# Two 3x3 convolutions of a residual stage, computed by a two-output three-tap scheme along the row

## The edit

`conv_pair` is written anew. An image is worked in 4 blocks of 14 rows (`NRB = 4`, 784 outputs). Along the row two neighbouring outputs are computed from four input columns by four products in place of six: VectorE forms the four differences and sums ("points") of the columns for the block's 16 rows, the three taps of each weight row become four weights (`split_points`, once), and the outputs are sums and differences of the four products. Each product is 3 rows x 3 matmuls of 392 columns, so a block is 36 matmuls and the stage 64 blocks (`NQ`). Products take 4 banks for a block, two blocks in turn. ScalarE rounds the points (hi), GpSimd forms the lo part, in two halves each. The loops over images are unrolled.

```diff
+RB = 14
+NRB = H // RB
+TW = W // 2
+PROD = RB * TW
+VROWS = RB + 2
+VLEN = VROWS * TW
+POINTS = (0, 3, 1, 2)
+SLOT = {j: i for i, j in enumerate(POINTS)}
+ORDER = (1, 2, 0, 3)
+def split_points(dve, raw, tmp, u_hi, u_lo, done, d0):
...
+    dve.tensor_tensor(even, w[:, :, 0, :], w[:, :, 2, :], ALU.add).then_inc(done, 1)
...
+    dve.tensor_scalar(even, even, 0.5, None, ALU.mult).then_inc(done, 1)
...
+    for e, half in enumerate((0.5, -0.5)):
+        dve.scalar_tensor_tensor(both[:, :, e, :], w[:, :, 1, :], half, even, ALU.mult, ALU.add).then_inc(done, 1)
+    dve.tensor_copy(hi[:, :, 0:2, :], w[:, :, 0:3:2, :]).then_inc(done, 1)
...
+    dve.tensor_copy(hi[:, :, 2:4, :], both).then_inc(done, 1)
...
 def conv_pair(nc, mk, a, X, bank, A, Bb, gn_tensor, gn_vector, gn_scalar, xblk, passed, s_gd, out):
+    NQ = 2 * NRB * B
...
+        pts = sb("points", [C, 4, VLEN])
+        v = sb("v_ring", [C, 3, 2, 4, VLEN], F32R)
+        y = sb("y_ring", [C, 2, PART])
...
             @block.gpsimd
...
+                def lo(q):
+                    for h in range(2):
+                        pool.wait_ge(s_hi, 2 * q + h + 1)
+                        pool.tensor_tensor(halves(v[:, q % 3, 1], h), halves(pts, h),
+                                           halves(v[:, q % 3, 0], h).bitcast(F32), ALU.subtract).then_inc(s_lo, 1)
...
             @block.scalar
...
+                def hi(q):
+                    if q >= 3:
+                        act.wait_ge(s_m, 4 * (q - 2))
+                    for h in range(2):
+                        act.wait_ge(s_pt, 2 * q + h + 1)
+                        act.activation(halves(v[:, q % 3, 0], h), halves(pts, h), ACT.Copy).then_inc(s_hi, 1)
+                def first(q):
+                    act.wait_ge(s_m, 4 * q + 1)
...
+                    act.activation(yp[q % 2][:, :, 1], bank[4 * (q % 2) + 1][:, 0:PROD], ACT.Copy).then_inc(s_s1, 1)
+                def finish(q):
+                    n, i, b = block_of(q)
+                    act.wait_ge(s_e, 4 * q + 4)
+                    if i:
+                        act.activation(y[:, q % 2], y[:, q % 2], ACT.Identity, bias=tb[:, n:n + 1], scale=sv[:, 1:2])\
+                            .then_inc(s_sc, 1)
+                    else:
...
+                        act.activation(mid[:, 1 + b * RB:1 + (b + 1) * RB, 1:1 + W],
...
+                for q in range(NQ):
...
+                    if q:
+                        finish(q - 1)
+                    if q + 2 < NQ:
+                        hi(q + 2)
+                    first(q)
+                    if 3 <= r < 3 + NRB and n + 1 < B:
+                        z_block(n + 1, r - 3)
...
             @block.vector
...
+                def points(q):
...
+                    dve.wait_ge(ready, n * NRB + min(b + 1, NRB - 1) + 1)
...
+                    if q:
+                        dve.wait_ge(s_lo, 2 * q - 1)
+                    dve.tensor_tensor(t[SLOT[0]], d[0], d[2], ALU.subtract)
+                    dve.tensor_tensor(t[SLOT[3]], d[1], d[3], ALU.subtract).then_inc(s_pt, 1)
+                    if q:
+                        dve.wait_ge(s_lo, 2 * q)
+                    dve.tensor_tensor(t[SLOT[1]], d[1], d[2], ALU.add)
+                    dve.tensor_tensor(t[SLOT[2]], d[2], d[1], ALU.subtract).then_inc(s_pt, 1)
+                def outputs(q):
...
+                    dve.wait_ge(s_s1, q + 1)
+                    dve.wait_ge(s_m, 4 * q + 2)
+                    dve.tensor_tensor(e, ps[2], o_, ALU.add).then_inc(s_e, 1)
+                    dve.scalar_tensor_tensor(o_, ps[2], -1.0, o_, ALU.mult, ALU.add).then_inc(s_e, 1)
+                    dve.wait_ge(s_m, 4 * q + 3)
+                    dve.wait_ge(s_e, 4 * q + 1)
+                    dve.tensor_tensor(e, ps[0], e, ALU.add).then_inc(s_e, 1)
+                def last_output(q):
+                    o_ = yp[q % 2][:, :, 1]
+                    dve.wait_ge(s_m, 4 * q + 4)
+                    dve.wait_ge(s_e, 4 * q + 3)
+                    dve.scalar_tensor_tensor(o_, bank[4 * (q % 2) + 3][:, 0:PROD], -1.0, o_, ALU.mult, ALU.add)\
+                        .then_inc(s_e, 1)
+                def add_x(q):
...
+                    dve.scalar_tensor_tensor(y[:, q % 2], xrows(n, b), A[:, n:n + 1], y[:, q % 2], ALU.mult, ALU.add)\
+                        .then_inc(s_f, 1)
...
+                    dve.scalar_tensor_tensor(xrows(n, b), y[:, q % 2], 0.0, xrows(n, b), ALU.max, ALU.add).then_inc(s_f, 1)
+                split_points(dve, raw[0], pts[:].rearrange("p s k -> p (s k)"), u[0][0], u[0][1], s_u, 0)
+                dve.wait_ge(s_u, SPLIT_STEPS)
+                points(0)
+                points(1)
+                split_points(dve, raw[1], raw[0].rearrange("p k c -> p (k c)"), u[1][0], u[1][1], s_u, SPLIT_STEPS)
+                for q in range(NQ):
+                    if q:
+                        last_output(q - 1)
+                    if q >= 2 and block_of(q - 2)[1]:
+                        add_x(q - 2)
+                    if q + 2 < NQ:
+                        points(q + 2)
+                    outputs(q)
...
             @block.tensor
...
+                for q in range(NQ):
...
+                    pe.wait_ge(s_lo, 2 * q + 2)
+                    if q >= 2:
+                        pe.wait_ge(s_s1, q - 1)
+                        pe.wait_ge(s_e, 4 * (q - 1))
+                    for j in ORDER:
+                        for dy in range(3):
+                            k = dy * 4 + SLOT[j]
+                            at = slice(dy * TW, dy * TW + PROD)
+                            ins = split_product(pe, bank[4 * (q % 2) + j][:, 0:PROD], (u[i][0][:, k, :], u[i][1][:, k, :]),
+                                                (v[:, q % 3, 0, SLOT[j], at], v[:, q % 3, 1, SLOT[j], at]), dy == 0, dy == 2)
+                        ins.then_inc(s_m, 1)
```

More of the change, by code:

```diff
@@ L783, in _ @@
                             ins.then_inc(s_cv, 1)
+RB = 14
+NRB = H // RB
+TW = W // 2
+PART = RB * W
+PROD = RB * TW
[5 more added lines that the diff above has]
+def split_points(dve, raw, tmp, u_hi, u_lo, done, d0):
+    w = raw.rearrange("p (y x) c -> p y x c", y=3)
+    even, both = tmp[:, 0:384].rearrange("p (y c) -> p y c", y=3), tmp[:, 384:1152].rearrange("p (y e c) -> p y e c", y=3, e=2)
+    hi, lo = (u[:].rearrange("p (y s) c -> p y s c", y=3) for u in (u_hi, u_lo))
+    dve.tensor_tensor(even, w[:, :, 0, :], w[:, :, 2, :], ALU.add).then_inc(done, 1)
+    dve.wait_ge(done, d0 + 1)
+    dve.tensor_scalar(even, even, 0.5, None, ALU.mult).then_inc(done, 1)
+    dve.wait_ge(done, d0 + 2)
+    for e, half in enumerate((0.5, -0.5)):
+        dve.scalar_tensor_tensor(both[:, :, e, :], w[:, :, 1, :], half, even, ALU.mult, ALU.add).then_inc(done, 1)
+    dve.tensor_copy(hi[:, :, 0:2, :], w[:, :, 0:3:2, :]).then_inc(done, 1)
+    dve.wait_ge(done, d0 + 4)
+    dve.tensor_copy(hi[:, :, 2:4, :], both).then_inc(done, 1)
+    dve.wait_ge(done, d0 + 6)
+    dve.tensor_tensor(lo[:, :, 0:2, :], w[:, :, 0:3:2, :], hi[:, :, 0:2, :].bitcast(F32), ALU.subtract).then_inc(done, 1)
+    dve.tensor_tensor(lo[:, :, 2:4, :], both, hi[:, :, 2:4, :].bitcast(F32), ALU.subtract).then_inc(done, 1)
+SPLIT_STEPS = 8
 def conv_pair(nc, mk, a, X, bank, A, Bb, gn_tensor, gn_vector, gn_scalar, xblk, passed, s_gd, out):
+    NQ = 2 * NRB * B
     with ExitStack() as ctx:
         sb, _, sem = mk(ctx)
-        c1, c2 = sb("c1", [C, 9, C]), sb("c2", [C, 9, C])
         bnv = sb("bnv", [C, 8])
@@ L793, in conv_pair @@
         tv = sb("tv", [C, 2])
+        tb = sb("tb", [C, B])
         root, tmp = sb("root", [C, 2]), sb("tmp", [C, 2])
[L795 to L806, removed]
+        u = [[sb(f"u{i}_{k}", [C, 12, C], F32R) for k in ("hi", "lo")] for i in (1, 2)]
@@ new lines, in conv_pair @@
+        z = sb("z_pad", [C, H + 2, W + 2])
+        mid = sb("mid_pad", [C, H + 2, W + 2])
+        pts = sb("points", [C, 4, VLEN])
+        v = sb("v_ring", [C, 3, 2, 4, VLEN], F32R)
+        y = sb("y_ring", [C, 2, PART])
+        s_w, s_z0 = sem("pair_weights_loaded"), sem("pair_pads_zero")
+        s_k, s_kr, s_u = sem("pair_bn_steps"), sem("pair_bn_root"), sem("pair_points_split")
+        s_z, s_pt, s_hi, s_lo = sem("z_ready"), sem("points_ready"), sem("points_hi_ready"), sem("points_lo_ready")
@@ L807, in conv_pair @@
+        s_m, s_s1, s_e = sem("products_ready"), sem("first_product_copied"), sem("outputs_formed")
+        s_mid, s_sc, s_f, s_st = sem("mid_ready"), sem("output_scaled"), sem("x_added"), sem("stored")
         o = out.rearrange("n c h w -> n c (h w)")
         v4 = bnv[:].rearrange("p (j q) -> p j q", j=2)
+        raw = [mid[:].rearrange("p r c -> p (r c)")[:, i * 1152:(i + 1) * 1152].rearrange("p (k c) -> p k c", k=9)
+               for i in range(2)]
+        yp = [y[:, i].rearrange("p (k e) -> p k e", e=2) for i in range(2)]
@@ L810, in conv_pair, with block_of, nth, xrows @@
+        def block_of(q):
+            n, r = divmod(q, 2 * NRB)
+            return n, r // NRB, r % NRB
```

(121 more changed lines are left out.)

## The computation

```python
def _L3_conv_ref(x, w1, w2, gamma1, beta1, mean1, var1, gamma2, beta2, mean2, var2):
    residual = x
    out = _conv3x3(x, w1, stride=1)               # 128 -> 128 channels, padding 1
    out = jax.nn.relu(_bn(out, gamma1, beta1, mean1, var1))
    out = _conv3x3(out, w2, stride=1)
    out = _bn(out, gamma2, beta2, mean2, var2)
    return jax.nn.relu(out + residual)
...
x = x + _L3_conv_ref(_gn(x), ...)
```

## The kernel as it stood

| | |
|---|---|
| time, median of 3 runs (lowest, highest) | 4207.37 us (4206.73, 4207.68) |
| the profiled execution's own time | 4205.37 us |
| its span in the trace | 4203.6 us |
| mean granted TensorE clock | 0.977 |
| PE busy, share of the span | 3997.0 us, 95% |
| DVE busy | 2135.5 us, 51% |
| ACT busy | 2060.9 us, 49% |
| POOL busy | 1433.0 us, 34% |

### Its profile

How to read it: one execution, slowest core, us unless ns; L and a number is a source line. 1 busy time by engine, 2 the same in 40 slices (tenths; PEclk the granted TensorE clock), 3 DMA queues, 4 the chain that set the end, 5 groups by cost and what they waited for, 6 DMA issues and landing times. The chain is left out here.

```text
span 4203.6 us, 108840 instructions
## 1 busy us (share of the span) xinstructions
PE 3997.0 (95%) x31732; PEld 3363.8 (80%) x31732; DVE 2135.5 (51%) x5990; ACT 2060.9 (49%) x5889; POOL 1433.0 (34%) x2954
## 2 busy tenths in 40 slices
PE   7989898989899999799999999999997998999999
PEld 5656565656566656599999999999996887888888
DVE  6878787878787878733333333333333222111112
ACT  5868686868686877644433333333333221232222
POOL 3636363636363635400033333333443211111111
PEclk9999999999999999999999999999998999999999
DMA  4111111111111111111100000000110000000000
GB/s 160 38 54 38 53 39 54 38 54 39 54 39 54 39 52 39 63 45 47 58 1 0 0 0 0 0 0 0 60 60 19 0 0 11 16 15 31 15 15 31
DMA packets 169847, 139.96 MB, mean 33 GB/s; under 512 B 32000, under 2 KB 158592, under 8 KB 166400
## 3 DMA queue, kind: packets, MB, share of 16 engines
q1 hardware_dynamic: 138240, 123.78, 8.9%
q10 hardware_dynamic: 31360, 12.87, 1.1%
HBM read 83.32 MB, written 53.22 MB: 32 GB/s over the span
## 5 line engine op out<-in xcount | busy, mean ns | idle before, releaser
L193 PE MATMUL bank<-h,w_hh 128*128 128x128 f32 x8032 | 933.8, 275 | 0.0
L193 PEld LDWEIGHTS bank<-h,w_hh 128*128 128x128 f32 x8032 | 917.0, 192 | 0.0
L1351 ACT ACTIVATE Pr<-bank,nmx 128x256 f32<-128x256 f32 x1568 | 722.5, 473 | 209.3 <-DVE nmx L1453 209.3
L238 ACT ACTIVATE h<-bank,bg 128x128 f32<-128x128 f32 x1008 | 370.3, 367 | 818.3 <-PE bank L193 818.2
L1453 DVE TENSOR_REDUCE nmx<-bank 128x1 f32<-128x256 f32 x1568 | 552.8, 413 | 62.4 <-PE bank L1608 59.7
L1283 POOL COPY kg<-kT 128x64 f32 x1568 | 300.3, 239 | 774.4 <-PE bank L1608 424.7
L1360 ACT ACTIVATE PT<-bank 128x512 f32<-128x512 f32 x784 | 426.9, 600 | 102.8 <-PE bank L1619 98.3
L1294 POOL TENSOR_TENSOR Pr<-Pr,rden 128x512 f32<-128x512 f32 x392 | 407.6, 1040 | 113.1 <-DVE rden L1512 90.3
L284 DVE SCALAR_TENSOR_TENSOR inp<-bank,b_in,tz 128x256 f32<-128x256 f32 x196 | 85.8, 479 | 697.7 <-ACT tz L221 697.7
L1619 PE MATMUL bank<-ident,Pr 128*128 128x128 f32 x3136 | 438.7, 284 | 0.0
L1619 PEld LDWEIGHTS bank<-ident,Pr 128*128 128x128 f32 x3136 | 344.0, 143 | 80.6 <-issue 77.6
(11 more groups left out here) (234 smaller groups left out, 7639.6 us busy)
## 6 DMA issues: line engine op xcount, KB each, us to landing
vg<-v_windows SPq DMA_DIRECT2D x1176, 32.0 KB, 2.1
first_gates<-gate_sums SPq DMA_DIRECT2D x28, 512.0 KB, 2.6
gate_sums<-first_gates SPq DMA_DIRECT2D x28, 512.0 KB, 3.6
X<-in_x SPq DMA_DIRECT2D x8, 1568.0 KB, 15.3
vg<-v_windows ACTq DMA_DIRECT2D x392, 32.0 KB, 2.3
x_backup<-X SPq DMA_DIRECT2D x8, 1568.0 KB, 5.8
out<-X SPq DMA_DIRECT2D x8, 1568.0 KB, 5.2
v_windows<-vst SPq DMA_DIRECT2D x56, 192.0 KB, 2.1
```

What stands on the lines that cost most here:

```text
L193: ins = pe.matmul(bank[m][:, tt * COLS:(tt + 1) * COLS], w_hh[:, k, m * 128:(m + 1) * 128], prev[:, k, :], start=False, stop=(k == NH - 1) ...
L238: act.activation(h[:, 2 * q + tt, m, :], bank[m][:, tt * COLS:(tt + 1) * COLS], ACT.Tanh, bias=bg[:, 0, m:m + 1]).then_inc(s_h, 1)
L1351: act.activation(Pr[:, par, j, :], bank[j][:, 0:KEYS], ACT.Exp, bias=nmx[:, par, j:j + 1], accum_out=den[:, par, j:j + 1])\
```

## Measured

The edit saved 3.5% of the run time.

The kernel after the change takes 4057.86 us (median of 4 runs, 4056.68 to 4059.08), the kernel before 4207.05 us beside it: a ratio of 0.9646, 95% interval 0.9629 to 0.9663, or 149.2 us less. The profiled execution took 4059.08 us, its span is 4057.3 us.

What follows compares the result with a forecast made beforehand. A chain of VectorE and ScalarE, in place of TensorE, was taken to bound the last stage: 3573 us for the loop's start + 513 + 8 of tail = 4094 us of span. Forecast time 4097 us, range 4035 to 4145.

Steps and rivals of the forecast that it cites:

- 0.183 us a matmul: Last stage, TensorE: a 392-column matmul at the same time per column, 36 taking 6.6 us, up to 211 us to gain.
- About half of TensorE's gain: Last stage: about half of up to 211 us expected, since VectorE and ScalarE form a chain as long as a block or longer.
- a chain of VectorE and ScalarE: Each block: last output 0.63, points 2.50, wait for rounding 0.93 and copy 0.50, three outputs 1.88, handovers 0.25: 6.7 us.
- three kinds of block: Of eight blocks an image, four add X (8.8 us), three wait for the middle (7.9), the plain one takes 6.7.
- the length of a block: Last stage: 8.8, 7.9 or 6.7 us by kind of block, 65.6 us an image, 521 for eight.
- The 7.9: Three of eight blocks: points wait for the middle's block that ScalarE has just begun, 1.1 us more, 7.9 in all.
- the 1.1 of the wait: Three of eight blocks: extra time while the points wait for the middle's block on ScalarE, 1.1 us.
- the quarter of a microsecond added for handovers: Each block's chain of VectorE and ScalarE: 0.25 us for handovers, within the 6.7 us.
- GpSimd's remainders, 4.4 us a block: Last stage's blocks: GpSimd's remainders, some 4.4 us a block, were said to fit.
- The loop would start near 3573 us: Ahead of the blocks: splitting the first weights, first points and their remainders put the loop's start near 3573 us.
- The way to end slower: Last stage: TensorE waits each block and falls to half clock, 13.2 us a block, about 4420 us; slower overall 0.05.

## Looking back

### Why the time fell by 149 us, and not by the 222 that TensorE gave up

The main cause of the gain is that TensorE, which was the limit, has a third less to do: the change makes two 3x3 convolutions with two thirds of the matmul columns, and lays the sums that this needs on VectorE, ScalarE and GpSimd. Before, TensorE was busy without a gap at 0.209 us a matmul. After, 2304 matmuls at 0.178 us would take 410 us in place of 632, 222 less. But a block of 14 rows takes 60.24 / 8 = 7.53 us, where TensorE needs 6.40: 64 x 1.13 = 72 us are given back, and 222 - 72 = 150 us is about what was measured. The stage outside its blocks stayed as long: from the batch norm's last constant to the end it took 651.9 us before and 501.0 after, some 20 us over 632 and 19 over 410 + 72.

The main cause of what is given back is a loop through three engines that no longer waits for TensorE: VectorE forms the points of the block two ahead, then waits 1.43 us for ScalarE, which works in order and rounds these points before it copies the first product; and in five blocks of eight VectorE's next operation is held for another 0.5 to 0.6 us by GpSimd (it ends only after GpSimd's running operation), which forms the remainders of the same points. With ScalarE's copy put first the kernel took 4034.6 us, with half of GpSimd's subtractions left out 4032.8, with both 3987.0, and there TensorE was busy without a gap at 6.40 us a block. With a third of TensorE's matmuls left out, an image still took 60.1 us.

Point by point, the prediction (4097 us, range 4035 to 4145) against this:

- TensorE would be cut to 0.183 us a matmul, worked out from its time per column, and would no longer be the limit. It was 0.178, and TensorE was not the limit.
- About half of TensorE's gain would go to a chain of VectorE and ScalarE, in the order given there: last output, additions, points of the block two ahead, the rounding, the copy of the first product, the outputs. The order held, and so did its three kinds of block (with the additions of X, waiting for the middle, and plain); a third was given back and not a half.
- The term that was mis-sized is the length of a block: 8.8, 7.9 and 6.7 us were forecast for the three kinds, 8.24, 6.97 and 6.37 measured, 60.24 for an image in place of 65.6, and 43 us less for eight. (The 7.9 was a slip: 6.7 and the 1.1 of the wait are 7.8, which is 2 us in all.) The sum laid durations end to end, but operations of an engine that follow without a wait overlap: four points of 0.62 us each start 0.54 us apart, so that they take 2.23 us and not 2.50; three outputs and the last took 2.09 us (1.61 + 0.48) and not 2.51; and the quarter of a microsecond added for handovers was in the 1.43 us of the wait already. Together that is 0.9 us of every block. The trace of before could have shown the overlap, as there too an addition of 0.62 us began 0.54 us after the start of the operation ahead of it.
- One step was wrong: that GpSimd's remainders, 4.4 us a block, simply fit. They take 4.2 us, but they hold VectorE: 4 x 0.53 + 0.61 = 2.7 us an image, 22 us in all, and 25 were won with half of them left out (4 of these ahead of the loop). This error ran against the one before it. With the holds taken away the kernel took 4032.8 us, under the range's lower end of 4035, so that the time came to lie inside the range is in part luck. The trace of before held the sign: at the start of this stage VectorE's operations were longer while GpSimd worked (the lines are in the last section).
- The loop would start near 3573 us; it began at 3579.2. The stages ahead ended 4.6 us later in this trace, and VectorE's making of the second convolution's weights, while GpSimd worked, took 8.8 us where the first one's took 5.4.
- The way to end slower, a TensorE that falls to the lower of its two clocks because it waits in every block, did not come about: after the stage's first 50 us the granted clock was 1.00 in each stretch of an image. It came in part with a third of the matmuls left out, where TensorE waited longer in each block: the granted clock was 0.83 to 0.94 in stretches of an image, and from 0.52 to 1.00 in stretches of 3 us within one, between the lower of its two levels (1.2 GHz) and the higher (2.4 GHz).

### What to carry to other kernels

When a change takes work from the full engine and gives it to idle ones, walk once round their loop in program order: an engine that works in order makes everything behind an instruction wait, whether it needs that instruction or not. Read the lengths from the starts of neighbouring rows, not from their durations. And where two waits stand in the same loop, taking away one shows little (23 and 25 us here) and both show the whole (71 us).

### What the runs showed of the hardware

A VectorE operation with both tensor operands in SBUF, the on-chip memory outside PSUM, was held until a running GpSimd subtraction ended, and itself ended 0.48 to 0.83 us after it. A 448-element sum took 1.24 us in place of 0.62, a 784-element one 1.55 in place of 1.03, and 2.74 in place of 0.97 where it came at the start of a GpSimd operation of 2.1 us. It goes both ways: when an addition slipped in between GpSimd's two operations, their pair took 4.92 us in place of 4.20. Operations with one operand in PSUM were not held (0.55 to 0.57 us with GpSimd at work). The Trainium skill, page "SBUF — State Buffer", section "Who interferes with whom", states this rule: VectorE's second input comes through a read port that it shares with GpSimd, and the loser waits for the whole instruction. The traces agree, in all the places above.

At the stage's start it also held an operation with a single input: a multiplication of 384 elements by a constant took 0.36 us in the split of the first weights, and 2.15 us in that of the second, with GpSimd at work from 3570.43 on. With half of each subtraction left out the second took 1.19 us.

```profile
3557.24 0.36 DVE L805 TENSOR_SCALAR points<-points 128x384 f32<-128x384 f32 x1
...
3570.94 2.15 DVE L805 TENSOR_SCALAR mid_pad<-mid_pad 128x384 f32<-128x384 f32 x1
```

```profile
3570.43 4.65 POOL L887 TENSOR_TENSOR v_ring<-points,v_ring 128x896 fp32r<-128x896 f32 x2 [2.08 <-ACT v_ring L917]
```

The same section of the Trainium skill's page names this operation among those that can run in a mode which takes the shared ports; no run here shows the mode itself, only the 1.8 us.

The kernel before shows the same at the start of its last stage, where VectorE rounds the weights of the two convolutions and forms their remainders, 1152 elements each. The first two operations began before GpSimd did, the other two, of the same sizes, while it worked, and took 0.86 and 0.74 us longer:

```profile
3551.91 0.76 DVE L919 CAST c_hi<-c 128x1152 fp32r<-128x1152 f32 x1
3552.70 1.36 DVE L921 TENSOR_TENSOR c_lo<-c,c_hi 128x1152 fp32r<-128x1152 f32 x1
3553.98 1.62 DVE L919 CAST c_hi<-c 128x1152 fp32r<-128x1152 f32 x1
3555.63 2.10 DVE L921 TENSOR_TENSOR c_lo<-c,c_hi 128x1152 fp32r<-128x1152 f32 x1
```

```profile
3553.52 6.16 POOL L838 TENSOR_TENSOR z_pad_lo<-z_ring,z_pad_hi 128x448 fp32r<-128x448 f32 x4 [8.47 <-ACT z_pad_hi L871]
```
